# Earlier first load of gathered rows, gates moved behind the experts, exponentials on VectorE, third norm behind the first GELU

## The chip, the cores and the metric

The kernel runs on one core of a Trainium2 chip. Its time is the device time of one launch in microseconds (us). The engines named below are TensorE (PE in the profile, PEld for its weight loads), VectorE (DVE), ScalarE (ACT), GpSimd (POOL) and SyncE (SP, whose queue issues plain transfers).

## What is computed

There are 4 sequences of 512 tokens of width 128, so 2048 tokens in 16 tiles of 128. Cut to what matters:

```python
x = L0_attn_x
x = x + _layernorm(attn(_layernorm(x)))      # circular convolution, decay over time, circular correlation
x = x + _layernorm(ffn(_layernorm(x)))

def ffn(xt):                                  # 8 experts, 2 per token
    probs = softmax(xt @ router_w)
    top_p, top_i = top_k(probs, 2)
    for e in range(8):
        gate_e = sum(where(top_i == e, top_p, 0))
        out = out + gate_e[:, None] * (gelu(xt @ w1[e]) @ w2[e])
```

The gate multiplies an expert's output row, so it may be applied before the two rows of a token are added, wherever they are.

## The kernel before

**Front stage.** Sequence by sequence (s = 0 to 3), TensorE transposes the tokens, runs them through the mixing matrix and through the decay matrix. VectorE adds the residual (`x1`), picks the two best experts of each token (`choose`), finds each token's row in its expert's region (`find_slots`, semaphore `slots_done`), finishes the standard deviations of the third norm by Newton steps (`one_over_std`), scales the logit differences (`exponents`, which writes `ldr`) and makes the gates (`gates(s)`, semaphore `gates_done`). ScalarE computes the exponentials (`exps`) and the normed rows (`normed(s, half)`, semaphore `n3_done`: two tiles each, then a copy for the second expert).

**Dispatch.** GpSimd writes the normed rows of 16 tiles, twice each (k = 0, 1), to `slots` in DRAM with 32 indirect transfers, called dispatches 0 to 31 below. Within each half sequence the order is k = 0 of both tiles, then k = 1 of both. So dispatch 10 is the last of tiles 0 to 4, dispatch 11 the last of tile 5, dispatch 16 the first of tile 8, dispatch 23 the last of tile 11, and dispatch 24 the first of tile 12. A row has 128 elements, its address and its gate.

**Experts.** 39 blocks of 128 gathered rows are computed in an order in which a block is loaded once it is certain to be full. `early_table(b)` and `late_table` on VectorE count which blocks are full after how many tiles (`EARLY_PHASES`, `LISTED`); they write `block_row` and `block_expert`, in three stretches: blocks 0 to 8, 9 to 16, 17 to 38. SyncE reads the table and loads blocks as `xg`, behind `wait_dispatched(i)` for the `READY_TILES`: blocks 0 to 4 after 6 tiles, 5 to 8 after 8 tiles, 9 to 16 after 12 tiles, the rest after 16. The loop on TensorE is, for each i: `turn_rows(i + 2)` (a transpose of `xg`), `up(i + 1)`, `down(i)`. ScalarE's loop is `rows_out(i + 2)` (copies the transposed rows out of PSUM), a part of `normed` if `NORMED_AT` names i, `gelu(i + 1)`, and the eviction of `y` of block i if it is in `EVICT_ACT` (blocks 0 to 8 and 30 to 38; VectorE has 9 to 29). `up` needs `rows_out`, `down` needs `gelu`. The order on each engine is the order in which the code is written. Ahead of the loop TensorE issues products on zeros (`warm_up`), 20 after the last decay product and 12 after `ranks(2)`; `ranks(3)` stands in the loop at `RANKED_AFTER`.

**End.** GpSimd sends blocks 0 to 36 back to `returned` in DRAM by 37 indirect transfers (returns 0 to 36), behind its dispatches. SyncE loads them as `yk` in 5 pieces: pieces 0 and 1 (tiles 0 to 7) after return 24, piece 2 (tiles 8 to 11) after return 30, pieces 3 and 4 later. VectorE adds the two rows of each token, takes the statistics, norms and adds the residual, pieces 0 to 2 with `put_together`, `early_one_over_std`, `finish`, and then pieces 3 and 4, whose rows get their gates there (`gated_together`).

Of the kernel before, what the change touches and what calls it, by code (L numbers as in the profile page):

```python
# [5 lines left out]
P = 128  # L6
D = 128
SEQS, SEQ = 4, 512
# [21 lines left out]
ROW = D + 2  # L30
ADDR, GATE = D, D + 1
# [13 lines left out]
EARLY_PHASES = (6, 8, 12)  # L45
LATE_PHASES = (8, 12, 14, 15, 16)
LISTED = (2, 3)
# [4 lines left out]
READY_TILES = (6, 8, 12, 16)  # L52
READY_STEPS = (full_blocks(6), FIRSTS[1], FIRSTS[2], BLOCKS)
# [23 lines left out]
RANKED_AFTER = 3  # L77
# [3 lines left out]
GROUP = 8  # L81
NORMED_AT = ((2, 1, 0), (3, 0, 4), (3, 1, 5))
GATED_SEQS = 3
# [9 lines left out]
def build(nc, x_in, keys_in, scalars_in, router_in, w1_in, w2_in, out, slots, returned):  # L93
    ctx = ExitStack()
    with ctx:
# [33 lines left out]
        sel = [sb(f"sel{i}", [P, K, P]) for i in range(len(KEPT))]  # L129
# [37 lines left out]
        ex = sb("ex", [P, SEQS, CHUNKS, E])  # L167
        esum = sb("esum", [P, SEQS, CHUNKS])
        einv = sb("einv", [P, SEQS, CHUNKS])
# [11 lines left out]
        gate1 = sb("gate1", [P, CHUNKS])  # L181
# [20 lines left out]
        seg_times = sb("seg_times", [P, STEPS[2], LATE_SEGS])  # L202
        step_blk = sb("step_blk", [P, STEPS[2]])
# [87 lines left out]
        ldr_done = sem("ldr_done")  # L291
        exp_done = sem("exp_done")
# [86 lines left out]
        def _(sp):  # L379
# [20 lines left out]
            found = rows_at(block_row, range(0, READY_STEPS[0]))  # L400
            wait_dispatched(0)
            load_blocks(found)
            found = rows_at(block_row, range(READY_STEPS[0], READY_STEPS[1]))
            wait_dispatched(1)
            load_blocks(found)
            sp.wait_ge(table_done[1], 2)
            found = rows_at(block_row, range(READY_STEPS[1], READY_STEPS[2]))
            wait_dispatched(2)
# [5 lines left out]
            found = rows_at(block_row, range(READY_STEPS[2], READY_STEPS[2] + GROUP))  # L414
            sp.wait_ge(spare_padded, 16)
            sp.wait_ge(padded, 16 * E)
            wait_dispatched(3)
            load_blocks(found)
            for first in range(READY_STEPS[2] + GROUP, BLOCKS, GROUP):
                load_blocks(rows_at(block_row, range(first, min(first + GROUP, BLOCKS))))  # L420
# [14 lines left out]
        def _(pool):  # L435
# [35 lines left out]
            pool.memset(rows[:, CHUNKS * GATED_SEQS:, :, GATE], 1.0).then_inc(consts, 1)  # L471
# [30 lines left out]
            pool.wait_ge(consts, 8)  # L502
# [33 lines left out]
        def _(act):  # L536
# [4 lines left out]
            act.activation(dtmp[:, 0:1], scalars[:, 1:2], ACT.Exp, scale=-1.0).then_inc(dexp_done, 1)  # L541
            def turned(s):
# [19 lines left out]

            def exps(s):
                act.wait_ge(ldr_done, s + 1)
                act.activation(ex[:, s, :, :], ldr[:, s, :, :], ACT.Exp).then_inc(exp_done, 1)
# [27 lines left out]
            exps(0)  # L593
# [3 lines left out]
            exps(1)  # L597
# [21 lines left out]
            exps(2)  # L619
            normed(2, 0)  # L620
            rows_out(0)
            rows_out(1)
            act.activation(warm[:], scalars[:, 0:1], ACT.Gelu_apprx_tanh)
            gelu(0)
            for i in range(BLOCKS):
# [7 lines left out]
                if i in EVICT_ACT:  # L633
                    act.wait_ge(down_mm, i + 1)
                    act.activation(y[i][:], y_ps[i % 2][:, 0:D], ACT.Copy, scale=xg[i][:, GATE:GATE + 1]) \  # L635
                        .then_inc(y_by_act, 1)
# [5 lines left out]
            exps(SEQS - 1)  # L642
# [163 lines left out]
        def _(dve):  # L806
# [176 lines left out]
            def exponents(s):  # L983
# [3 lines left out]
                dve.tensor_tensor(out=ldr[:, s, :, :], in0=ldif[:, s, :, :],  # L987
                                  in1=rstd3(s).unsqueeze(2).broadcast_to(full), op=ALU.mult).then_inc(ldr_done, 1)
# [5 lines left out]
            def gates(s):  # L994

                dve.wait_ge(exp_done, s + 1)
                at = then(dve.tensor_reduce(out=esum[:, s, :], in_=ex[:, s, :, :], axis=AX.X, op=ALU.add))
                yield
                passed(at)
                at = then(dve.reciprocal(einv[:, s, :], esum[:, s, :]))  # L1000
                yield
                passed(at)
                if s < GATED_SEQS:
                    dve.tensor_copy(rows[:, of_seq(s), 0, GATE], einv[:, s, :]).then_inc(gates_done, 1)
                second = rows[:, of_seq(s), 1, GATE] if s < GATED_SEQS else gate1[:]
                dve.tensor_tensor(out=second, in0=ex[:, s, :, 1], in1=einv[:, s, :], op=ALU.mult) \
                    .then_inc(gates_done, 1)
                yield

            def early_table(b):  # L1010
# [4 lines left out]
                new = slice(1, 3) if b == 0 else slice(3, 4)  # L1015
# [3 lines left out]
                counted = cums[:, 1, 1::2, :] if b == 0 else cums[:, 2, CHUNKS - 1:, :]  # L1019
# [119 lines left out]
            run(spread(1, 1))  # L1139
            run(exponents(0))  # L1140
            run(find_slots(0))
            run(gates(0))
# [15 lines left out]
            for s in range(1, SEQS):  # L1158
# [7 lines left out]
                if s < GATED_SEQS:  # L1166
                    run(exponents(s))
                    table = early_table(s - 1)
                    for _ in range(3):
                        next(table)  # L1170
                    run(gates(s))
                    run(table)
# [7 lines left out]
            run(exponents(SEQS - 1))  # L1180

            dve.wait_ge(table_done[2], 2)
            fetched = W1_BY_ACT + W1_AHEAD
            for i in EVICT_DVE:
# [6 lines left out]
            assert fetched == BLOCKS  # L1191
            for n, i in enumerate(KEPT):
                dve.wait_ge(xg_loaded[i], 16)
                dve.tensor_tensor(out=sel[n][:], in0=last_addr[:], op=ALU.is_equal,
# [20 lines left out]
            def gated_together(i):  # L1215
# [3 lines left out]
                for t in range(first, end):  # L1219
                    c = t - CHUNKS * (SEQS - 1)  # L1220
                    dve.tensor_scalar(yk[:, t, 0:D], yk[:, t, 0:D], einv[:, SEQS - 1, c:c + 1], None, ALU.mult) \
                        .then_inc(yk_gated, 1)
                for t in range(first, end):
                    c = t - CHUNKS * (SEQS - 1)
                    dve.wait_ge(yk_gated, c + 1)
                    sent = dve.scalar_tensor_tensor(out=ff[:, t, :], in0=yk[:, t, D:2 * D], scalar=gate1[:, c:c + 1],
# [3 lines left out]
            def last_together():  # L1230

                c = CHUNKS - 1
# [3 lines left out]
                                         scalar=einv[:, SEQS - 1, c:c + 1], in1=ff[:, LAST_TILE, :],  # L1236
                                         op0=ALU.mult, op1=ALU.add).then_inc(last_sent, 1)
                dve.wait_ge(last_sent, 2)
                dve.scalar_tensor_tensor(out=ff[:, LAST_TILE, :], in0=sel_ps[1], scalar=gate1[:, c:c + 1],
# [49 lines left out]
            run(gates(SEQS - 1))  # L1289
            dve.wait_ge(gates_done, K * GATED_SEQS + 1)  # L1290
# [35 lines left out]
```

## Time and profile before

| what | value |
|---|---|
| median of 3 runs | 138.02 us (137.99 to 138.15) |
| profiled execution, whole | 137.12 us |
| its span in the profile | 135.4 us |
| TensorE busy | 113.6 us, 84% |
| VectorE busy | 88.5 us, 65% |
| ScalarE busy | 73.3 us, 54% |
| GpSimd busy | 85.0 us, 63% |
| mean granted TensorE clock | 0.953 of full speed |

The profiled execution lies 1.7 us above its span. Times in the profile are counted from the start of the span. The granted clock is full (2.4 GHz) where the profile says 1.00 and half (1.2 GHz) where it says 0.50.

### The profile page before, as it was taken

To read this page: it belongs to the slowest core of one execution; us is meant where nothing else is said; L and a number is where in the kernel's file an instruction comes from. 1 tells how busy PE (TensorE), PEld (TensorE's weight loads), DVE (VectorE), ACT (ScalarE), POOL (GpSimd) and SP (SyncE) were. 2 spreads that over 40 slices of the span, in tenths; PEclk is the share of its full clock that TensorE was granted. 3 is DMA by queue.
4 is the path that set the end of the run, shared out by engine and by line. 5 is a ranking of instruction groups with operands and counts; after the bars stand their busy time and mean duration, and the time that the engine had idled before them with its cause. 6 is when DMAs were issued, how large, how long until landed. Compare 5 with 4: busy or idle time off the path is not lost.

```text
span 135.4 us, 3478 instructions
## 1 busy us (share of the span) xinstructions
PE 113.6 (84%) x963; PEld 110.9 (82%) x963; DVE 88.5 (65%) x449; ACT 73.3 (54%) x192; POOL 85.0 (63%) x118
## 2 busy tenths in 40 slices
PE   6989998669739799999999999999999999990000
PEld 6989998469739699999999999999999999990000
DVE  0668798998999994489537563225431933899950
ACT  3053639734592985895546556665664556653000
POOL 5954737578777778478777877877876644520510
PEclk9999999999995999999999999999999999999655
DMA  2999990011113451155615464521118515139120
GB/s 22 269 353 407 386 320 16 20 44 61 63 41 96 120 118 64 39 139 143 179 58 147 114 153 122 149 72 44 58 58 212 180 37 198 34 107 273 37 78 0
DMA packets 19105, 17.03 MB, mean 126 GB/s; under 512 B 2368, under 2 KB 15936, under 8 KB 19088
## 3 DMA queue, kind: packets, MB, share of 16 engines
q1 hardware_dynamic: 14976, 11.33, 29.8%
q0 software_dynamic: 2240, 4.56, 10.1%
q10 hardware_dynamic: 1872, 0.92, 2.6%
q8 instruction: 9, 0.15, 0.4%
q14 instruction: 8, 0.07, 0.2%
HBM read 10.07 MB, written 6.73 MB: 124 GB/s over the span
## 4 chain that ended last, share of the span: by engine, by line
PE 58%; DVE 25%; DMA 5%; ACT 4%; issue 4%; DVEq 0%; ACTq 0%
PE ret_ps L776 20%; PE u_ps L764 11%; PE ret_ps L764 11%; PE ret_ps L652 4%; PE ret_ps L687 3%; DVE yk L1277 3%; DMA yk<-returned_dram 3%; DVE st L847 2%; PE u_ps L671 2%; PE ret_ps L685 2%; DMA returned_dram<-y,xg 2%; PE xt_ps L747 2%; PE u_ps L747 2%; DVE st L1202 1%; DVE x L861 1%
## 5 line engine op out<-in xcount | busy, mean ns | idle before, releaser
L527 POOL DMA_INDIRECT returned_dram<-y,xg x37 | 36.0, 972 | 16.2 <-issue 6.7
L776 PE MATMUL ret_ps<-w,hid_t 128*128 x312 | 41.2, 275 | 0.0
L507 POOL DMA_INDIRECT slots_dram<-rows,slot_of x32 | 31.7, 990 | 12.6 <-issue 9.0
L776 PEld LDWEIGHTS ret_ps<-w,hid_t 128*128 128x128 f32 x312 | 38.0, 192 | 0.1
L764 PE MATMUL u_ps<-xg_t,w_now 128*128 128x128 f32 x160 | 21.3, 276 | 0.7 <-ACT xg_t L610 0.7
L764 PE MATMUL ret_ps<-xg_t,w_now 128*128 128x128 f32 x152 | 20.3, 276 | 0.0
L764 PEld LDWEIGHTS u_ps<-xg_t,w_now 128*128 128x128 f32 x160 | 19.5, 192 | 0.9 <-issue 0.9
L1189 DVE TENSOR_SCALAR y<-ret_ps,xg 128x128 f32<-128x128 f32 x21 | 7.3, 350 | 19.2 <-PE ret_ps L776 18.0
L764 PEld LDWEIGHTS ret_ps<-xg_t,w_now 128*128 128x128 f32 x152 | 18.5, 192 | 0.0
L616 ACT ACTIVATE hid_t<-u_ps 128x512 f32<-128x512 f32 x20 | 11.9, 595 | 10.2 <-PE u_ps L764 10.2
L1155 DVE COPY w_now<-w 128x512 f32 x30 | 12.5, 438 | 6.7 <-issue 5.2
L616 ACT ACTIVATE hid_t<-ret_ps 128x512 f32<-128x512 f32 x19 | 11.3, 595 | 9.4 <-PE ret_ps L764 9.3
L687 PE MATMUL ret_ps<-nmx,decay_m 128*128 128x136 f32 x80 | 11.9, 279 | 0.0
L687 PEld LDWEIGHTS ret_ps<-nmx,decay_m 128*128 128x128 f32 x80 | 10.5, 190 | 0.0
L482 POOL TENSOR_SCALAR ve<-mv 128x4 f32<-128x4 f32 (+2 forms) x10 | 1.9, 193 | 13.0 <-DVE mv L1205 6.8
L490 POOL TENSOR_TENSOR rstd<-ve,minus_half 128x4 f32<-128x4 f32 (+2 forms) x10 | 9.1, 910 | 0.8
L635 ACT ACTIVATE y<-ret_ps,xg 128x128 f32<-128x128 f32 x18 | 6.6, 366 | 4.8 <-PE ret_ps L776 4.8
L652 PE MATMUL xt_ps<-warm_src 128*128 128x128 f32 x64 | 9.2, 313 | 0.0
L556 ACT ACTIVATE nmx<-u_ps,rstd 128x144 f32<-128x144 f32 x16 | 5.7, 378 | 6.3 <-PE u_ps L671 6.3
L652 PEld LDWEIGHTS xt_ps<-warm_src 128*128 128x128 f32 x64 | 8.9, 227 | 0.0
L847 DVE BATCH_NORM_STATS2 st<-x 128x6 f32<-128x128 f32 x32 | 7.6, 275 | 0.0
L652 PE MATMUL ret_ps<-warm_src 128*128 128x128 f32 x28 | 5.9, 408 | 1.1 <-DVE warm_src L824 1.1
(177 smaller groups left out, 187.3 us busy)
## 6 DMA issues: line engine op xcount, KB each, us to landing
xg<-slots_dram SPq DMA_DIRECT2D x39, 65.0 KB, 2.3
w<-w_dram SPq DMA_DIRECT2D x1, 2048.0 KB, 10.4
yk<-returned_dram SPq DMA_DIRECT2D x3, 512.0 KB, 5.0
x<-x_dram SPq DMA_DIRECT2D x4, 256.0 KB, 5.7
out_dram<-x ACTq DMA_DIRECT2D x3, 256.0 KB, 3.7
returned_dram<-y,xg POOLq DMA_INDIRECT x37, 2.8
slots_dram<-pads SPq DMA_DIRECT2D x8, 65.0 KB
slots_dram<-rows,slot_of POOLq DMA_INDIRECT x32, 2.3
```

The costliest lines, as they stand in the source:

```text
L490: pool.tensor_tensor(out=rstd[n][:, first:end], in0=ve[n][:, first:end], in1=minus_half[:, 0:end - first], op=ALU.pow).then_inc(rstd_done[ ...
L507: pool.indirect_dma_start(out=slots, out_offset=bass.IndirectOffsetOnAxis(ap=slot_of[:, t, k:k + 1], axis=0), in_=rows[:, t, k, :], in_off ...
L527: pool.indirect_dma_start(out=returned, out_offset=bass.IndirectOffsetOnAxis(ap=xg[i][:, ADDR:ADDR + 1].bitcast(I32), axis=0), in_=y[i][:] ...
L616: act.activation(hid_t[i % 2][:].rearrange("p c t -> p (c t)"), up_ps[i % 2], ACT.Gelu_apprx_tanh).then_inc(gelu_done, 1)
L635: act.activation(y[i][:], y_ps[i % 2][:, 0:D], ACT.Copy, scale=xg[i][:, GATE:GATE + 1]) \
L652: pe.matmul(where, warm_src[:], warm_src[:], start=True, stop=True)
L687: mm = pe.matmul(ret_of(s, c), decay_m[:, P * (c - b):P * (c - b + 1)], nmx[s % 2][:, b, 0:WD], start=False, stop=b == c)
L764: mm = pe.matmul(up_ps[i % 2][:, P * c:P * (c + 1)], w1_now[i % W1_DEEP][:, P * c:P * (c + 1)], xg_t[i % 2][:], start=True, stop=True)
L776: mm = pe.matmul(y_ps[i % 2][:, 0:D], hid_t[i % 2][:, c, :], w2[:, bass.ds(e, 1), c, :].rearrange("p a f -> p (a f)"), start=c == 0, stop= ...
L847: dve.bn_stats(st[n][:, t, :], src).then_inc(stats_done[n], 1)
L1155: dve.tensor_copy(w1_now[i % W1_DEEP][:], w1[:, bass.ds(e, 1), :].rearrange("p a f -> p (a f)")) \
L1189: dve.tensor_scalar(y[i][:], y_ps[i % 2][:, 0:D], xg[i][:, GATE:GATE + 1], None, ALU.mult) \
```

## The change

The gate column leaves the rows (130 to 129 elements). Dispatches no longer wait for gates. No exponential is left on ScalarE but the one of the decay, so the GELU table is loaded at the start. VectorE computes all exponentials at once by a polynomial, in 18 instructions of two per eviction from block 18 on, into arrays over `nmx`, and then three instructions for the gates of all tiles; pieces 0 to 2 are multiplied by their gates when they come back. Blocks are released after 5, 6, 7 and 8 tiles (3, 2, 2, 2 blocks) instead of after 6 and 8 (5, 4). The first half of sequence 2's third norm goes from ahead of `rows_out(0)` to iteration 0, behind `gelu(0)`; the halves of sequence 3 go from iterations 4 and 5 to 6 and 7; `ranks(3)` from 3 to 4. The core of the diff:

```diff
-EARLY_PHASES = (6, 8, 12)
+EARLY_PHASES = (5, 6, 7, 8, 12)
-LISTED = (2, 3)
+LISTED = (4, 5)
-READY_TILES = (6, 8, 12, 16)
+READY_TILES = (5, 6, 7, 8, 12, 16)
-RANKED_AFTER = 3
+RANKED_AFTER = 4
-NORMED_AT = ((2, 1, 0), (3, 0, 4), (3, 1, 5))
-GATED_SEQS = 3
+NORMED_AT = ((2, 0, 0), (2, 1, 1), (3, 0, 6), (3, 1, 7))
+EXP_FROM = 18
...
             for s in range(SEQS):
                 pool.wait_ge(slots_done, s + 1)
-                if s < GATED_SEQS:
-                    pool.wait_ge(gates_done, K * (s + 1))
...
             act.activation(dtmp[:, 0:1], scalars[:, 1:2], ACT.Exp, scale=-1.0).then_inc(dexp_done, 1)
+            act.activation(warm[:], scalars[:, 0:1], ACT.Gelu_apprx_tanh)
...
-            exps(2)
-            normed(2, 0)
             rows_out(0)
             rows_out(1)
-            act.activation(warm[:], scalars[:, 0:1], ACT.Gelu_apprx_tanh)
             gelu(0)
...
-            run(exponents(0))
             run(find_slots(0))
-            run(gates(0))
+            run(exponents(0))
...
                 for n, part in enumerate((720, 120, 24, 6, 2, 1)):
                     passed(at)
                     at = then(dve.scalar_tensor_tensor(out=exp_q[(n + 1) % 2], in0=exp_q[n % 2],
                                                        scalar=1.0 / part, in1=exp_r[0], op0=ALU.add, op1=ALU.mult))
                     yield
...
+                if i >= EXP_FROM:
+                    next(exponentials, None)
+                    next(exponentials, None)
                 dve.wait_ge(down_mm, i + 1)
-                dve.tensor_scalar(y[i][:], y_ps[i % 2][:, 0:D], xg[i][:, GATE:GATE + 1], None, ALU.mult) \
-                    .then_inc(y_by_dve, 1)
+                dve.tensor_copy(y[i][:], y_ps[i % 2][:, 0:D]).then_inc(y_by_dve, 1)
...
                 dve.wait_ge(yk_loaded[i], 16)
+                pair = yk[:, first:end, :].rearrange("p t (k d) -> p t k d", k=K)
+                dve.tensor_tensor(out=pair, in0=pair, op=ALU.mult,
+                                  in1=gate[:, first:end, :].unsqueeze(3).broadcast_to([P, end - first, K, D])) \
+                    .then_inc(yk_gated, end - first)
+                dve.wait_ge(yk_gated, end)
                 dve.tensor_tensor(out=ff[:, first:end, :], in0=yk[:, first:end, 0:D], in1=yk[:, first:end, D:2 * D],
```

ScalarE, from the last of its 9 weight copies (`w_now`) to the second GELU (`hid_t`), before:

```order
L603 ACTIVATE w_now<-w 128x512
L565 ACTIVATE ex<-ldr 128x32
L576 ACTIVATE rows<-x,shift,root 128x128 x2
L580 ACTIVATE rows<-rows 128x2x128
L610 ACTIVATE xg_t<-xt_ps 128x128
L610 ACTIVATE xg_t<-u_ps 128x128
L623 ACT_TABLE_LOAD
```

and the same place of the changed kernel:

```order
L600 ACTIVATE w_now<-w 128x512
L607 ACTIVATE xg_t<-xt_ps 128x128
L607 ACTIVATE xg_t<-u_ps 128x128
L613 ACTIVATE hid_t<-u_ps 128x512
L607 ACTIVATE xg_t<-xt_ps 128x128
L575 ACTIVATE rows<-x,shift,root 128x128 x2
L579 ACTIVATE rows<-rows 128x2x128
L613 ACTIVATE hid_t<-ret_ps 128x512
```

The exponential, the table load and the norm (`rows`) have left the way to the first `xg_t` and the first GELU; the norm now stands behind that GELU.

VectorE, at one piece that comes back (`yk`), before:

```order
L1194 TENSOR_TENSOR sel<-last_addr,xg 128x256 x2
L1211 TENSOR_TENSOR yk<-yk 128x4x128
L1202 BN_STATS st<-yk 128x6 x4
L1205 BN_AGGR mv<-st 128x2 x4
L1211 TENSOR_TENSOR yk<-yk 128x4x128
```

and in the changed kernel:

```order
L1215 TENSOR_TENSOR seg_past<-last_addr,xg 128x256 x2
L1233 TENSOR_TENSOR yk<-yk,gate 128x1024
L1237 TENSOR_TENSOR yk<-yk 128x4x128
L1223 BN_STATS st<-yk 128x6 x4
L1226 BN_AGGR mv<-st 128x2 x4
```

Each of the pieces 0 to 2 has one more instruction over 1024 elements ahead of its addition.

## Rows read from the trace of the kernel before

**Rows 1.** The page: chain by engine; costliest groups, VectorE's evictions (count, busy, mean ns, idle before)

```profile
PE 58%; DVE 25%; DMA 5%; ACT 4%; issue 4%; DVEq 0%; ACTq 0%
...
L1189 DVE TENSOR_SCALAR y<-ret_ps,xg 128x128 f32<-128x128 f32 x21 | 7.3, 350 | 19.2 <-PE ret_ps L776 18.0
```

**Rows 2.** The chain that ended last, in order: start us, us, what

```profile
45.51 1.13 PE u_ps L764 x8
...
107.42 2.23 DMA returned_dram<-y,xg
...
113.70 0.70 DVE yk L1211
```

**Rows 3.** ScalarE's timeline: start, us, engine, line, operation [idle before]

```profile
45.10 0.26 ACT L610 ACTIVATE xg_t<-xt_ps 128x128 f32<-128x128 f32 x1
...
45.55 1.28 ACT L623 ACT_TABLE_LOAD   x1
...
46.95 0.58 ACT L616 ACTIVATE hid_t<-u_ps 128x512 f32<-128x512 f32 x1
...
55.74 0.88 ACT L576 ACTIVATE rows<-x,shift,root 128x128 f32<-128x128 f32 x2
```

**Rows 4.** GpSimd's timeline: third norm's square root, dispatches and a return

```profile
22.33 1.01 POOL L490 TENSOR_TENSOR rstd<-ve,minus_half 128x4 f32<-128x4 f32 x1
25.02 1.12 POOL L507 DMA_INDIRECT slots_dram<-rows,slot_of  x1 [1.69 <-ACT rows L576]
...
39.15 0.95 POOL L507 DMA_INDIRECT slots_dram<-rows,slot_of  x1 [0.30 <-issue]
...
45.62 0.95 POOL L507 DMA_INDIRECT slots_dram<-rows,slot_of  x1 [0.47 <-issue]
...
54.45 0.96 POOL L507 DMA_INDIRECT slots_dram<-rows,slot_of  x1 [0.30 <-issue]
57.02 0.96 POOL L507 DMA_INDIRECT slots_dram<-rows,slot_of  x1 [1.60 <-ACT rows L576]
...
60.80 1.77 POOL L507 DMA_INDIRECT slots_dram<-rows,slot_of  x1 [0.30 <-issue]
...
102.29 0.96 POOL L527 DMA_INDIRECT returned_dram<-y,xg  x1 [0.30 <-issue]
```

**Rows 5.** SyncE's queue, first loads of blocks 0 and 9

```profile
41.64 0.38 SPq L397 DMA_DIRECT2D xg<-slots_dram  x1
...
56.98 4.30 SPq L397 DMA_DIRECT2D xg<-slots_dram  x8
```

**Rows 6.** VectorE's timeline: first gates, two tables

```profile
23.37 0.19 DVE L997 TENSOR_REDUCE esum<-ex 128x4 f32<-128x32 f32 x1 [0.16 <-ACT ex L565]
...
23.95 0.18 DVE L859 TENSOR_TENSOR lr<-ret_ps,rstd 128x32 f32<-128x32 f32 x1
...
33.88 0.30 DVE L1045 TENSOR_TENSOR list_past<-list_end,step_no 128x135 f32<-128x135 f32 x1
...
60.67 1.06 DVE L1103 TENSOR_TENSOR seg_past<-seg_end,step_no 128x880 f32<-128x880 f32 x1
```

**Rows 7.** TensorE by stretches: us, busy (instructions), granted clock, DMA, GB/s

```profile
27.05:30.46 3.41, 2.16 (x25) 1.00 0.14 44
...
37.28:40.70 3.42, 1.15 (x16) 0.99 0.14 46
40.70:44.11 3.41, 3.41 (x18) 0.51 0.38 96
```

**Rows 8.** TensorE's timeline: `ranks(2)`, then transposes of blocks 0, 8 and 9

```profile
39.55 0.19 PE L694 MATMUL rank_ps<-picks,below 128*128 128x32 bf16 x1 [3.08 <-DVE picks L902]
...
44.32 0.30 PE L747 MATMUL xt_ps<-delta,xg 128*128 128x128 f32 x1
...
58.88 0.30 PE L747 MATMUL xt_ps<-delta,xg 128*128 128x128 f32 x1
...
60.99 0.30 PE L747 MATMUL u_ps<-delta,xg 128*128 128x128 f32 x1
```

More of the change, by code:

```diff
@@ L51 @@
 MOST = max(STEPS[2], EARLY_STEPS)
-READY_TILES = (6, 8, 12, 16)
-READY_STEPS = (full_blocks(6), FIRSTS[1], FIRSTS[2], BLOCKS)
+READY_TILES = (5, 6, 7, 8, 12, 16)
+READY_STEPS = tuple(full_blocks(tiles) for tiles in READY_TILES[:-1]) + (BLOCKS,)
 PIECES = ((0, 4), (4, 8), (8, 12), (12, 14), (14, 16))
@@ L202, in build @@
         seg_times = sb("seg_times", [P, STEPS[2], LATE_SEGS])
+        sel = [seg_past[:].rearrange("p n s -> p (n s)")[:, K * P * n:K * P * (n + 1)]
+               .rearrange("p (k d) -> p k d", k=K) for n in range(len(KEPT))]
         step_blk = sb("step_blk", [P, STEPS[2]])
@@ L596, in _ @@
             scaled(3)
-            exps(1)
             normed(1, 0)
@@ L986, in exponents @@
                 passed(less[s])
-                dve.tensor_tensor(out=ldr[:, s, :, :], in0=ldif[:, s, :, :],
-                                  in1=rstd3(s).unsqueeze(2).broadcast_to(full), op=ALU.mult).then_inc(ldr_done, 1)
+                then(dve.tensor_tensor(out=ldr[:, s, :, :], in0=ldif[:, s, :, :],
+                                       in1=rstd3(s).unsqueeze(2).broadcast_to(full), op=ALU.mult))
                 yield
@@ L1001, in gates @@
                 yield
                 passed(at)
[L1003 to L1007, printed above, removed]
+                at = then(dve.scalar_tensor_tensor(out=exp_r[0], in0=exp_k, scalar=-LN2_HIGH, in1=flat,
+                                                   op0=ALU.mult, op1=ALU.add))
@@ new lines, in gates @@
+                yield
+                passed(at)
+                at = then(dve.scalar_tensor_tensor(out=exp_r[1], in0=exp_k, scalar=-LN2_LOW, in1=exp_r[0],
+                                                   op0=ALU.mult, op1=ALU.add))
+                yield
+                passed(at)
+                at = then(dve.tensor_scalar(exp_r[0], exp_r[1], -0.5, 0.5, ALU.max, ALU.min))
+                yield
+                then(dve.tensor_scalar(exp_scale.bitcast(I32), exp_k, 127.0, float(1 << 23), ALU.add, ALU.mult))
@@ new lines, in gates @@
+                yield
+                passed(at)
+                at = then(dve.tensor_scalar(exp_q[0], exp_r[0], 1.0 / 5040, None, ALU.mult))
+                yield
+                for n, part in enumerate((720, 120, 24, 6, 2, 1)):
+                    passed(at)
+                    at = then(dve.scalar_tensor_tensor(out=exp_q[(n + 1) % 2], in0=exp_q[n % 2],
+                                                       scalar=1.0 / part, in1=exp_r[0], op0=ALU.add, op1=ALU.mult))
+                    yield
@@ new lines, in gates @@
+                passed(at)
+                at = then(dve.scalar_tensor_tensor(out=ex[:].rearrange("p t e -> p (t e)"), in0=exp_q[0], scalar=1.0,
+                                                   in1=exp_scale, op0=ALU.add, op1=ALU.mult))
+                yield
+                passed(at)
+                at = then(dve.tensor_reduce(out=esum[:], in_=ex[:], axis=AX.X, op=ALU.add))
+                yield
+                passed(at)
+                at = then(dve.reciprocal(einv[:], esum[:]))
+                yield
@@ L1008, in gates @@
+                passed(at)
+                dve.tensor_tensor(out=gate[:], in0=ex[:, :, 0:K], in1=einv[:].unsqueeze(2).broadcast_to([P, TILES, K]),
+                                  op=ALU.mult).then_inc(gates_done, 1)
                 yield
@@ L1165, in _ @@
                 run(one_over_std(s - 1), find_slots(s))
[L1166 to L1172, printed above, removed]
+                run(exponents(s))
+                if s < SEQS - 1:
+                    run(early_table(s - 1))
             passed(steps[0])
@@ L1179, in _ @@
             late_table()
-            run(exponents(SEQS - 1))
             dve.wait_ge(table_done[2], 2)
             fetched = W1_BY_ACT + W1_AHEAD
+            exponentials = gates()
             for i in EVICT_DVE:
```

87 lines of the change are left out of this document (40 added, 47 removed).

## The prediction

> **What bounds the kernel now.** I read the chain that ended last first, by engine and then in order of time. By engine it is TensorE for 58% and VectorE for 25% [rows 1]. In order of time it has three parts. Up to 43.9 us it is the front stage, the last half of it VectorE. Then ScalarE's half norm and the copy of block 0's rows lead to the first expert product at 45.51 [rows 2], and TensorE works without a gap to block 30. At 107.42 the chain leaves TensorE: return 30 takes 2.23, SyncE loads piece 2, and VectorE starts on it at 113.70 and is busy to the end [rows 2]. So an earlier end of the last block is worth nothing by itself; what counts is when return 30 starts, and how long VectorE's tail is. The reader should then look at the timelines of ScalarE [rows 3], GpSimd [rows 4] and SyncE [rows 5] around the start of the blocks, since those three feed TensorE, and at VectorE and TensorE ahead of it [rows 6 to 8].
>
> **The first dispatch.** Dispatch 0 starts at 25.02 [rows 4]. The gates behind which it waits are ready when VectorE goes on at 23.95 [rows 6]; with 0.1 for the last of them to end that is 0.98 from release to start. Without gates it waits for `slots_done`, which VectorE gives ahead of 23.37, less the 0.15 of `exponents`: 23.07. GpSimd is itself free at 23.34 (22.33 + 1.01) [rows 4]. By 23.07 + 0.98 the start is 24.05, by 23.34 and a queue gap of 0.30 it is 23.64; I take 24.05, as the long gap is what this first one showed. All of 0 to 15 move 0.97 earlier.
>
> **First load.** SyncE's first load follows dispatch 11 by 41.64 - 39.15 = 2.49 [rows 4, 5]. Now it follows dispatch 10, one pitch earlier. The pitch is (54.45 - 45.62) / 7 = 1.26 [rows 4], so dispatch 10 is at 39.15 - 1.26 - 0.97 = 36.92, the load at 39.41, and the transpose, 44.32 - 41.64 = 2.68 behind it [rows 5, 8], at 42.1. More, shorter groups cost SyncE two more reads of the table. TensorE's products of the blocks before hide them, about 2 us a block (60.99 - 58.88 [rows 8]), so I cost them at nothing, with a gain excluded; without that cover it would be as much as one block's 2 per read.
>
> **TensorE ahead of it.** VectorE drops four small instructions for each of the first two sequences: 23.37 to 23.95 is 0.58 [rows 6]. After the first it has to wait for GpSimd's 23.34, so it gains 0.53, after the second 0.58. The first table grows from 135 to 279 elements in three instructions. At (1.06 - 0.30) / (880 - 135) = 1.02 ns an element [rows 6] that is 0.15 each, 0.45. `ranks(2)` goes from 39.55 to about 38.9, and TensorE's idle time ahead of it from 3.08 to 2.4 [rows 8]. Then come the 12 warm-up products. They are 24 passes. At half clock 18 of its instructions filled 3.41 [rows 7], 0.19 each or somewhat more; at full clock half of that makes 2.3 to 2.8, so they end by 41.9, just ahead of block 0. In the profile they ran mostly at half clock (0.51 from 40.70 on), behind a stretch in which TensorE was busy 1.15 of 3.42; a stretch with 2.16 of 3.41 was followed by full clock [rows 7]. The same stretch would now hold 1.8, nearer to the second. So I take full clock; at half clock they end at 43 to 43.5 and block 0 starts 1.0 to 1.3 later.
>
> **Start of the blocks.** From transpose to `up(0)` ScalarE's copy takes about 0.3 + 0.4 (45.10 to 45.51 is the second part [rows 2, 3]): `up(0)` at 42.8, 2.7 earlier. The half norm (0.88 for two tiles and a copy [rows 3]) is no longer ahead, nor is the table load of 1.28 [rows 3], which moves into the idle time of the start. `gelu(0)` follows `up(0)` by 1.15, at 43.95 instead of 46.95 [rows 3]. The half norms in iterations 0 and 1, 1.3 each, lie beside 2 us of products per block and cost TensorE nothing, though with little to spare.
>
> **Block 9.** Its load waits for dispatch 23, and that hangs on dispatch 16, whose rows are now normed behind `gelu(0)`: 43.95 + 0.6 (GELU) + 0.15 (copy) + 0.44 (one tile) = 45.1. From a norm's end to the dispatch is 57.02 - (55.74 + 0.44) = 0.84 [rows 3, 4]. So dispatch 16 starts at 45.9, where it was 45.62 [rows 4]: it does not move. Nor does the load at 56.98 [rows 5], which becomes 57.2, with its transpose at 59.2 to 59.9. TensorE would be there at 60.99 - 2.7 = 58.3 [rows 8]. It waits 1 to 1.5, and of the 2.7 about 1.5 remain. This is what is late next.
>
> **GpSimd's queue.** Dispatch 24 waits for the norm that is now in iteration 6. ScalarE gets there at 58.88 - 2.7 + 0.45 = 56.6 (the transpose of block 8 [rows 8] and its copy), the first tile is done at 57.05, and dispatch 24 starts at 57.9, 0.87 later than 57.02 [rows 4]. From there on the queue never waits: before, return 27 started at 102.29 with no wait beyond the usual 0.30 [rows 4], so return 30 could have started at 102.29 + 3 x 1.26 = 106.07, and started at 107.42 for want of its block. Now its block is ready at 107.42 - 1.5 = 105.9, and the queue arrives at 106.07 + 0.87 = 106.95. GpSimd sets return 30, and of 1.5 only 0.47 is left.
>
> **Stretched transfers.** Dispatch 27 took 1.77 instead of 0.96; it began at 60.80, while VectorE's comparison of 880 elements ran from 60.67 for 1.06 [rows 4, 6]. It will probably meet the same comparison again. The new multiplication by gates for piece 0 starts when that piece has come back. Return 24 starts at 102.29 - 3.78 + 0.87 = 99.4, takes 2.2 like return 30, and a load 4.0 (113.70 - 109.65 [rows 2]), which makes 105.7 to 106; return 30 may start in the middle of it, 1.2 long; the 1.2 or the 0.8 of dispatch 27 bound the delay from above, nothing from below. I take 0.3 for it and for the exponentials together. The Trainium skill, SBUF — State Buffer, section "SBUF: two separate sides", says that VectorE and GpSimd share a port pair as an exclusive lock, which a VectorE instruction takes in a two-port mode, or with two inputs in SBUF against a GpSimd operation that reads SBUF. By it the multiplication and ten of the exponential instructions would each hold back a transfer that starts in them. Dispatch 27 agrees with it; weight copies of one input beside returns show no stretch.
>
> **Exponentials and evictions.** 18 instructions on 128 elements, at about 0.3 (135 elements [rows 6]), two per block, are 0.6 a block. VectorE waits 18.0 in all for TensorE ahead of its 21 evictions [rows 1], 0.86 each, so they are hidden; without that idle time each would delay the eviction, and so `down` two blocks on, by up to 0.3. The narrower row and plain copies for evictions I cost at nothing, as the block's products hide them.
>
> **Tail.** Pieces 0 and 1 get 1.25 more each in VectorE's idle time ahead of 113.70: nothing. Piece 2's multiplication lies on the path: 1024 elements, from 880 at 1.06 [rows 6], are 1.20, with the wait for its result 1.25. Against it go the three gate instructions of sequence 3 between pieces 2 and 3; the same ones of sequence 0, with one more, take 0.58 from 23.37 to 23.95 [rows 6], and I take 0.6. The tail grows by 0.63.
>
> **Sum.** -0.47 (return 30) + 0.3 (stretch) + 0.63 (tail) = +0.46 on the span of 135.4, or on 137.12 of the profiled execution. The median of the runs shown is 138.02, 0.9 above that execution; I put the same difference on it: 138.5.
>
> **Rivals.** (1) *Faster: the queue isn't the limit.* If dispatch 24 starts before 57.15, because ScalarE reaches the norm in iteration 6 earlier, return 30 comes early enough to pay for the tail: -1.34 + 0.63 = -0.7, and if TensorE is 1.8 ahead -1.2; 137.3, down to 136.9. For it: the gap of 1.60 ahead of dispatch 24 now [rows 4] shows there is room. Against it: the norm stands two iterations later. (2) *Dispatch 27 isn't stretched*: the queue gains 0.81, and the sum is -0.35, 137.7; for it, the two need to miss each other by half a microsecond only; against it, both move by about the same time. (3) *No change*: no stretch by the multiplication, +0.16, or half the gain of (1); 138.1. (4) *Half clock in the warm-ups*: block 0, `gelu(0)`, dispatches 16 and 24 all come 1.1 later, return 30 too; +1.5, 139.5. For it: the row with half clock [rows 7]. Against it: less idle time. (5) *The exponentials hold the returns*: ten instructions of 0.3 delay the queue by their length, up to 3, of which 1.3 in the middle; 139.8. The page named above is what would make it so. Against it: it asks that each meets a start.
>
> **How the numbers follow.** A measurement here can tell 0.2% (0.28 us) from no change. Chances: my forecast (138.3 to 138.9) 0.29, rival 1 0.24, rival 2 0.10, rival 3 0.20, rival 4 0.12, rival 5 0.05. The forecast and rivals 4 and 5 are slower: 0.46. Rival 3 is the same: 0.20. Rivals 1 and 2 are faster: 0.34. The range goes from rival 1's lower end, 136.9, to rival 4's 139.5 and leaves out rival 5 and parts of 1 and 4.
>
> **What would show it.** Right: first expert product near 42.8; TensorE idle for 1 to 1.5 ahead of block 9's transpose, near 59.5; dispatch 24 near 57.9; returns 25 to 30 at the bare pitch of 1.26; `yk` multiplied in about 1.2. Wrong: no idle time at block 9, returns that wait for evictions at 30, half clock between 39 and 43, or a dispatch 24 ahead of 57.

## The result, and the profile after

The changed kernel takes 139.5 us (median of 4 runs, 139.05 to 140.89), the kernel before beside it 138.0 (136.97 to 138.15). The ratio is 1.0154, with a 95% interval of 1.011 to 1.0198: it is slower by 1 to 2%. The forecast of 138.5 had the direction and a third of the size. The profiled execution took 139.05 us with a span of 137.2, 1.8 above the span of before. Everything below is read against that 1.8. The profiled execution is the fastest of the four, so it stands for the change at its best.

The page of the changed kernel, in the same columns as [rows 1]: the chain by engine, then three groups.

```profile
DVE 32%; POOL 28%; PE 16%; issue 14%; DMA 5%; ACT 2%; DVEq 0%; ACTq 0%
...
L528 POOL DMA_INDIRECT returned_dram<-y,xg x37 | 37.1, 1003 | 12.4 <-issue 10.4
L510 POOL DMA_INDIRECT slots_dram<-rows,slot_of x32 | 31.4, 980 | 14.6 <-issue 7.9
L1209 DVE COPY y<-ret_ps 128x128 f32<-128x128 f32 x21 | 6.1, 289 | 14.2 <-PE ret_ps L768 14.2
```

TensorE held 58% of the chain before [rows 1] and holds 16% now; GpSimd holds 28%. So what leads up to return 30 is no longer TensorE's products but GpSimd's row of transfers. The same thing in GpSimd's own timeline, with the idle time in brackets: dispatches 0, 16, 23, 24 and 26, then returns 29, 30 and 32.

```profile
24.31 1.12 POOL L510 DMA_INDIRECT slots_dram<-rows,slot_of  x1 [0.62 <-ACT rows L575]
...
46.41 0.95 POOL L510 DMA_INDIRECT slots_dram<-rows,slot_of  x1 [1.98 <-ACT rows L575]
...
55.24 0.96 POOL L510 DMA_INDIRECT slots_dram<-rows,slot_of  x1 [0.30 <-issue]
59.34 0.97 POOL L510 DMA_INDIRECT slots_dram<-rows,slot_of  x1 [3.14 <-ACT rows L575]
...
61.87 1.44 POOL L510 DMA_INDIRECT slots_dram<-rows,slot_of  x1 [0.30 <-issue]
...
106.99 0.96 POOL L528 DMA_INDIRECT returned_dram<-y,xg  x1 [0.30 <-issue]
108.26 1.13 POOL L528 DMA_INDIRECT returned_dram<-y,xg  x1 [0.30 <-issue]
...
110.95 1.66 POOL L528 DMA_INDIRECT returned_dram<-y,xg  x1 [0.30 <-issue]
```

Dispatch 24 waits 3.14 for normed rows and starts at 59.34, 2.32 later than before [rows 4]. From it to return 30 no transfer waits for anything but the bare 0.30: 48.92 us for 38 of them, 1.29 each. Return 30 starts at 108.26, 0.84 later than before [rows 2], where it had waited 0.69 for its block.

The rows that dispatch 24 waits for come from ScalarE. Its timeline shows the first GELU with the norm of sequence 2 behind it, and the transposed rows of block 8 with the first norm of sequence 3 behind them.

```profile
44.48 0.60 ACT L613 ACTIVATE hid_t<-u_ps 128x512 f32<-128x512 f32 x1 [1.14 <-PE u_ps L756]
...
45.13 0.88 ACT L575 ACTIVATE rows<-x,shift,root 128x128 f32<-128x128 f32 x2
...
57.91 0.27 ACT L607 ACTIVATE xg_t<-xt_ps 128x128 f32<-128x128 f32 x1
58.07 0.88 ACT L575 ACTIVATE rows<-x,shift,root 128x128 f32<-128x128 f32 x2
```

One tile of the norm is done at 58.07 + 0.44, and the dispatch follows 0.83 behind. ScalarE isn't busy ahead of 57.91; it stands at this point of its program because TensorE transposes block 8 only at 57.53. TensorE's timeline: `ranks(2)`, the transpose and the first product of block 0, the second product of block 1, and the transposes of blocks 8 and 9.

```profile
39.61 0.19 PE L686 MATMUL rank_ps<-picks,below 128*128 128x32 bf16 x1 [3.36 <-DVE picks L894]
...
42.59 0.27 PE L739 MATMUL xt_ps<-delta,xg 128*128 128x128 f32 x1
...
43.32 1.13 PE L756 MATMUL u_ps<-xg_t,w_now 128*128 128x128 f32 x8 [0.35 <-ACT xg_t L607]
...
48.31 1.15 PE L768 MATMUL ret_ps<-w,hid_t 128*128 x8 [0.64 <-DVE x L853]
...
57.53 0.27 PE L739 MATMUL xt_ps<-delta,xg 128*128 128x128 f32 x1
...
59.48 0.33 PE L739 MATMUL u_ps<-delta,xg 128*128 128x128 f32 x1
```

The first product is 2.19 earlier than before, 43.32 against 45.51 [rows 2], but block 8's transpose only 1.35, 57.53 against 58.88 [rows 8]. In between, `down(1)` waited 0.64 for VectorE. VectorE's timeline has what it waited for, the residual of sequence 3; further down, piece 2 (multiplication, addition).

```profile
47.05 1.12 DVE L853 SCALAR_TENSOR_TENSOR x<-ret_ps,root,x 128x128 f32<-128x128 f32 x4
...
114.80 1.22 DVE L1233 TENSOR_TENSOR yk<-yk,gate 128x1024 f32<-128x1024 f32 x1 [0.91 <-DMA yk<-returned_dram]
116.13 0.69 DVE L1237 TENSOR_TENSOR yk<-yk 128x512 f32<-128x512 f32 x1
```

Piece 2 starts 1.10 later than before (114.80 against 113.70 [rows 2]): 0.84 from return 30, the rest in the transfer and its load (6.54 from one start to the other, 6.28 before). VectorE's last instruction ends at 132.38, 17.58 behind that start, against 130.54 and 16.84 before. So the 1.8 of the span is 0.84 (return 30 starts later) + 0.26 (transfer and load) + 0.74 (VectorE's tail). Of the 0.26, 0.17 is return 30's own length: 1.13, where it took 0.96.

The late row of transfers reached TensorE a second time. Block 17 is the first that is loaded after all 16 tiles, so its load waits for dispatch 31, which starts at 68.67, where it was 66.66. The load is issued at 73.68, where it was 70.59. TensorE's transpose of block 17, then ScalarE's eviction of block 30:

```profile
75.69 0.33 PE L739 MATMUL u_ps<-delta,xg 128*128 128x128 f32 x1 [0.80 <-DMA xg<-slots_dram]
...
106.28 0.28 ACT L629 ACTIVATE y<-ret_ps 128x128 f32<-128x128 f32 x1 [0.30 <-PE ret_ps L768]
```

That eviction was at 106.78 before: of the 2.19 that TensorE was ahead at its first product, 0.50 is left at block 30. It is still about 1.4 earlier than return 30 needs it, so here this wait costs nothing.

### The profile page after: what moved, and what is told of

It is laid out like the page before. It is cut to its first block, busy times and chain, and to the rows that moved or that the text cites. A ratio compares the mean times of both kernels' runs of the same rounds, so it can differ in the third digit from the quotient of the medians.

```text
span 137.2 us, 3481 instructions
## 1 busy us (share of the span) xinstructions
PE 112.1 (82%) x963; PEld 109.5 (80%) x963; DVE 94.5 (69%) x454; ACT 69.9 (51%) x187; POOL 85.8 (63%) x117
## 4 chain that ended last, share of the span: by engine, by line
DVE 32%; POOL 28%; PE 16%; issue 14%; DMA 5%; ACT 2%; DVEq 0%; ACTq 0%
POOL returned_dram L528 21%; POOL slots_dram L510 5%; PE ret_ps L644 5%; DVE st L839 4%; PE ret_ps L768 3%; DVE yk L1300 3%; DMA yk<-returned_dram 3%; DVE x L853 3%; DVE mv L843 2%; DMA returned_dram<-y,xg 2%; PE ret_ps L679 2%; POOL rstd L493 1%; DVE st L1223 1%; PE ret_ps L756 1%; PE u_ps L756 1%
## 5 line engine op out<-in xcount | busy, mean ns | idle before, releaser
L528 POOL DMA_INDIRECT returned_dram<-y,xg x37 | 37.1, 1003 | 12.4 <-issue 10.4
L1209 DVE COPY y<-ret_ps 128x128 f32<-128x128 f32 x21 | 6.1, 289 | 14.2 <-PE ret_ps L768 14.2
L629 ACT ACTIVATE y<-ret_ps 128x128 f32<-128x128 f32 x18 | 5.0, 276 | 5.1 <-PE ret_ps L768 5.1
L644 PE MATMUL xt_ps<-warm_src 128*128 128x128 f32 x64 | 7.6, 276 | 0.0
L607 ACT ACTIVATE xg_t<-xt_ps 128x128 f32<-128x128 f32 x20 | 5.5, 276 | 3.7 <-PE xt_ps L739 2.7
L644 PEld LDWEIGHTS xt_ps<-warm_src 128*128 128x128 f32 x64 | 7.3, 192 | 0.0
```

The source lines that it names most:

```text
L528: pool.indirect_dma_start(out=returned, out_offset=bass.IndirectOffsetOnAxis(ap=xg[i][:, ADDR:ADDR + 1].bitcast(I32), axis=0), in_=y[i][:] ...
L644: pe.matmul(where, warm_src[:], warm_src[:], start=True, stop=True)
L1209: dve.tensor_copy(y[i][:], y_ps[i % 2][:, 0:D]).then_inc(y_by_dve, 1)
```

## The experiments

Each ran on a chip together with the kernel before. Three groups shared a chip and a median of before: 137.31, 137.37 and 137.91 us. Ratios are to the kernel before beside it, and it is the ratios that are compared below; half of an interval is 0.3 to 0.6%. Times inside a run are those of its one profiled execution.

**The change again.** No edit.

> The changed kernel as it is, so that the variants beside it have their own base. Theory Q (GpSimd's queue sets the end: the late third norm puts dispatch 24 at 59.3 us, and the queue then runs without a wait to return 30): 139.5, return 30 near 108.3 in the profile with the bare gap of 0.30 ahead of it. Theory C (half clock in the warm-up products of some executions): times that spread over 1 to 2 us, the slower ones with the lower mean clock.

Measured: 139.25 us (138.6 to 139.76, 6 runs), ratio 1.0124 (1.008 to 1.0167). This execution had half clock in the warm-ups. Its stretches of time (TensorE, its weight loads, VectorE, ScalarE, GpSimd, each busy us and count; then the granted clock):

```profile
39.00:41.00 2.00, 1.54 (x20) 1.55 (x21) 1.93 (x15) 2.00 (x5) 1.39 (x3) 1.00 0.26 41
41.00:44.00 3.00, 3.00 (x17) 2.94 (x15) 2.68 (x21) 0.42 (x1) 2.39 (x3) 0.50 0.67 160
```

and TensorE's first product and block 9, with dispatch 24 of GpSimd:

```profile
44.59 1.13 PE L756 MATMUL u_ps<-xg_t,w_now 128*128 128x128 f32 x8 [0.25 <-ACT xg_t L607]
61.00 0.33 PE L739 MATMUL u_ps<-delta,xg 128*128 128x128 f32 x1 [1.39 <-DMA xg<-slots_dram]
...
59.35 1.11 POOL L510 DMA_INDIRECT slots_dram<-rows,slot_of  x1 [1.88 <-ACT rows L575]
```

Here TensorE starts 1.27 later than in the execution above and doesn't meet the residual. It comes to block 8 at 57.55, the same, so dispatch 24 is at 59.35, the same, and return 30 at 108.89. Dispatch 16, behind `gelu(0)`, moves to 47.68, and block 9's transpose waits 1.39 for its load and comes at 61.00, where it was 60.99 before [rows 8]: nothing is left of TensorE's lead. The clock doesn't order the six executions: the fastest (138.6) had the lowest mean clock, 0.939, the slowest (139.76) had 0.945.

**More products to keep the clock.**

```diff
-WARMING_AGAIN = 20
+WARMING_AGAIN = 32
```

> The changed kernel with 32 instead of 20 warm-up products after the last decay product, so that TensorE idles about 0.6 instead of 3.4 ahead of ranks of sequence 2. Theory C: no stretch of half clock near 40 us, the slowest executions fall to the fastest, median 139.0 or less and a spread under 0.5. Rival: the spread comes from elsewhere and stays, median 139.5.

Measured: 139.32 us (138.45 to 141.02, 6 runs), 1.0119 (1.0057 to 1.018). The clock stayed full from 39 to 46, the first product was at 42.91, and yet the time is that of the change, and the spread is no smaller. So the first account of the expectation missed and its rival held. Dispatch 24 of GpSimd, then piece 0's multiplication on VectorE:

```profile
58.78 1.15 POOL L510 DMA_INDIRECT slots_dram<-rows,slot_of  x1 [2.96 <-ACT rows L575]
...
109.20 1.23 DVE L1233 TENSOR_TENSOR yk<-yk,gate 128x1024 f32<-128x1024 f32 x1 [4.22 <-DMA yk<-returned_dram]
```

Return 30 was at 108.32. In this execution piece 0 also came back late, and pieces 0, 1 and 2 then followed each other without a gap, piece 2 at 115.69. Half clock occurs, but it is not what makes the change slow.

**Sequence 3's norm one iteration earlier.**

```diff
-NORMED_AT = ((2, 0, 0), (2, 1, 1), (3, 0, 6), (3, 1, 7))
+NORMED_AT = ((2, 0, 0), (2, 1, 1), (3, 0, 5), (3, 1, 6))
```

> The changed kernel with the halves of sequence 3's third norm one iteration earlier, in 5 and 6. Theory Q: dispatch 24 starts 1.9 earlier, near 57.5, return 30 too, up to the time at which block 30 is ready: -1.9, about 137.6. Theory T (the longer tail and TensorE's wait for the residual make the loss, the queue only follows): dispatch 24 moves, the time does not, 139.5.

Measured: 138.96 us (137.98 to 140.42, 6 runs), 1.0137 (1.0085 to 1.0189). The profiled execution, at half clock, was at its lower end: dispatch 24 no longer waits (57.57, 0.30), and return 30 is at 107.44 and waits for its block again, with a span of 136.2. One iteration takes the queue back to where dispatch 16 puts it (47.46), and no further. In the median the gain over the change doesn't show: theory Q expected 137.6, and the other five executions took 138.68 to 140.42. This run alone doesn't bear the queue out, and why only one of its executions was fast stays open.

**Only sequence 3's norm, and `ranks(3)`, where they were.**

```diff
-RANKED_AFTER = 4
+RANKED_AFTER = 3
-NORMED_AT = ((2, 0, 0), (2, 1, 1), (3, 0, 6), (3, 1, 7))
+NORMED_AT = ((2, 0, 0), (2, 1, 1), (3, 0, 4), (3, 1, 5))
```

> The changed kernel with only sequence 3's half norms back in iterations 4 and 5 and the ranks at 3; sequence 2's first half stays behind the first GELU. Theory Q: dispatch 24 follows 23 at the bare pitch near 57.6, block 9's rows are late as before (transpose near 61), return 30 waits for its block near 107.4; 138.3, half of the loss. Rival (the late norms of sequence 3 make the whole loss): 137.5.

Measured: 138.48 us (136.91 to 139.46, 12 runs), 1.0025 (0.999 to 1.0061). GpSimd, dispatch 24 and return 30:

```profile
56.24 0.95 POOL L510 DMA_INDIRECT slots_dram<-rows,slot_of  x1 [0.30 <-issue]
...
106.09 1.34 POOL L528 DMA_INDIRECT returned_dram<-y,xg  x1 [0.92 <-ACT y L629]
```

This is an execution of 137.04, near the lowest. Dispatch 24 is 3.1 earlier than in the change, and return 30 waits for its block once more. About 1.0 of the 1.2% is gone, which is more than the half that theory Q gave and nearer to its rival, the whole.

**Only sequence 2's first half where it was.**

```diff
-NORMED_AT = ((2, 0, 0), (2, 1, 1), (3, 0, 6), (3, 1, 7))
+NORMED_AT = ((2, 1, 0), (3, 0, 6), (3, 1, 7))
...
+            normed(2, 0)
             rows_out(0)
```

> The changed kernel with only sequence 2's first half norm back ahead of the first transposed rows; sequence 3's stay in iterations 6 and 7, ranks at 4. Theory Q: dispatch 16 starts near 44.5 and block 9 is no longer waited for, but dispatch 24 is still at 59.5 or later, the queue runs bare to return 30 near 108.7: no gain, 139.3. Rival (the half norm behind the first GELU makes the loss): 137.5.

Measured: 140.17 us (139.36 to 140.91, 6 runs), 1.0151 (1.0108 to 1.0194). Dispatch 16 is early (44.62), but the first product is at 44.98, block 8's transpose at 59.19, and dispatch 24 at 60.99 behind an idle time of 6.57. Return 30 is at 109.85. An early dispatch 16 is of no use while sequence 3's norm hangs on TensorE's arrival at block 8.

**The whole norm where it was.** Both edits above together, so that everything else of the change stays.

> The changed kernel with the third norm's places and ranks of sequence 3 as before (first half of sequence 2 ahead of the first transposed rows, sequence 3 in iterations 4 and 5, ranks at 3). Theory Q: dispatch 16 starts near 45 and dispatch 24 near 56.5 instead of 46.4 to 47.7 and 59.3; return 30 is near 107.0, set by its block; about 1.5 less, 137.8. Theory T: only the start of the blocks moves, 139.3.

Measured: 137.27 us (137.04 to 138.56, 12 runs), 1.0004 (0.9973 to 1.0035). Dispatch 24 is at 56.08 and return 30 at 106.28, 1.14 earlier than before; VectorE's end is at 130.68, where it was 130.54. The rest of the change gains 1.14 up to return 30. Between return 30 and piece 2 it loses 0.60 (6.88, before 6.28; return 30 took 1.34 here), and in the tail 0.68 (17.52, before 16.84), so nothing is left.

**The kernel before with the norm's new places alone.**

```diff
-RANKED_AFTER = 3
+RANKED_AFTER = 4
-NORMED_AT = ((2, 1, 0), (3, 0, 4), (3, 1, 5))
+NORMED_AT = ((2, 0, 0), (2, 1, 1), (3, 0, 6), (3, 1, 7))
...
             exps(2)
-            normed(2, 0)
```

> The kernel before with the third norm's new places alone (behind the first GELU and its table load; iterations 6 and 7; ranks at 4). Theory Q: dispatch 16 near 48, dispatch 24 near 60, return 30 near 109.5, 2 us slower than before with the tail unchanged, 139.4. Rival (the places are harmless without the rest of the change): 137.4.

Measured: 139.53 us (138.22 to 140.62, 12 runs), 1.0101 (1.0066 to 1.0135). GpSimd, dispatch 24 and return 30:

```profile
60.08 1.01 POOL L507 DMA_INDIRECT slots_dram<-rows,slot_of  x1 [2.10 <-ACT rows L576]
...
109.55 0.96 POOL L527 DMA_INDIRECT returned_dram<-y,xg  x1 [0.30 <-issue]
```

The new places of the norm and of `ranks(3)`, with no other part of the change, cost 1%, although the first product came 0.85 earlier (44.66). Piece 2 starts at 115.82, 2.12 later than before, and the tail behind it is 16.85, as before: the whole loss lies ahead of return 30.

**No multiplication of pieces 0 to 2.** The instruction at L1233 is taken out, its wait too.

```diff
-                dve.tensor_tensor(out=pair, in0=pair, op=ALU.mult,
-                                  in1=gate[:, first:end, :].unsqueeze(3).broadcast_to([P, end - first, K, D])) \
-                    .then_inc(yk_gated, end - first)
-                dve.wait_ge(yk_gated, end)
...
```

> The changed kernel without the multiplication of pieces 0 to 2 by their gates; this part of the computation is left out. Theory T: the tail is 1.3 shorter (the multiplication took 1.23 and 0.1 to the next), 138.2. If return 30 is also held back by the multiplication of piece 0, up to 0.2 more. Theory Q alone says nothing else.

Measured: 138.43 us (137.56 to 139.69, 12 runs), 1.0061 (1.0033 to 1.0089), 0.6% under the change. From piece 2's start to VectorE's end it is 16.18, where the change has 17.58 and before 16.84. The tail is 1.40 shorter, a little more than the 1.3 expected, but the median only 0.8: in this execution piece 2 started 7.07 behind return 30 (115.69 and 108.62), not 6.54.

**No exponentials.**

```diff
-                if i >= EXP_FROM:
-                    next(exponentials, None)
-                    next(exponentials, None)
...
-            run(exponentials)
+            dve.memset(gate[:], 0.5).then_inc(gates_done, 1)
```

> The changed kernel without the exponentials: the gates are set to 0.5, this part of the computation is left out. Theory E (two-input instructions of VectorE hold back the transfers that GpSimd issues): returns 8 to 20 lose their stretches of 0.1 to 0.2, return 30 comes up to 0.4 earlier, 138.9. Rival: no stretch belongs to them, 139.3.

Measured: 138.93 us (137.76 to 140.14, 12 runs), 1.0106 (1.0072 to 1.0141), inside the interval of the change run again (1.008 to 1.0167). Dispatch 24 is at 59.28 and return 30 at 108.40, as with them. The intervals don't tell a cost of 0.3 us from none.

**Gates applied in the addition.** The unscaled exponential of the better expert is 1, so a token's sum is the first row plus the second times one exponential, up to a factor that a norm takes out, if its epsilon is multiplied by the square of the sum of exponentials. The multiplication goes:

```diff
-                dve.tensor_tensor(out=pair, in0=pair, op=ALU.mult,
...
+                for t in range(first, end):
+                    dve.scalar_tensor_tensor(out=ff[:, t, :], in0=yk[:, t, D:2 * D], scalar=ex[:, t, 1:2],
+                                             in1=yk[:, t, 0:D], op0=ALU.mult, op1=ALU.add).then_inc(ff_done, 1)
```

> The changed kernel with a shorter tail: a token's rows are added as first + ratio x second, with the ratio the second exponential, in one instruction a tile; the division by the sum goes into the last norm, as 1e-5 times the square of the sum in place of 1e-5. Theory T: 2.05 per piece becomes 1.1, and pieces 3 and 4 lose 0.8, so -1.7, 137.6. Rival (the loads of piece 2 set its start so that the rest is hidden): under -0.8.

Measured: 137.2 us (136.59 to 138.18, 12 runs), 0.9972 (0.9943 to 1.0002), 1.5% under the change run again. Dispatch 24 is still at 59.26 and return 30 at 108.49; the tail from piece 2's start (114.81) is 15.82, 1.76 shorter than the change's and 1.02 shorter than before. So this is more than a cure of the tail's 0.74: it takes a part out that the kernel before also had.

**Both.** The addition with exponentials, and the whole norm where it was.

> Both of the two: shorter tail, and the third norm's places as before. If the two losses stand one behind the other, the gains add: -3.2 against the changed kernel, 136.1, 1.2 below the kernel before. If one hides the other, 137.0 or more.

Measured: 135.0 us (134.84 to 135.32, 6 runs), 0.9824 (0.9787 to 0.9861). It beats both kernels. Chain by engine, then return 30 of GpSimd and piece 2 of VectorE:

```profile
PE 55%; DVE 24%; DMA 8%; POOL 4%; issue 3%; ACT 1%; DVEq 0%; POOLq 0%
...
106.11 0.96 POOL L533 DMA_INDIRECT returned_dram<-y,xg  x1 [0.93 <-ACT y L635]
...
112.46 1.14 DVE L1236 SCALAR_TENSOR_TENSOR yk<-yk,ex 128x128 f32<-128x128 f32 x4 [3.06 <-DMA yk<-returned_dram]
```

TensorE has 55% of the chain again (58% before). The two effects add up: 1.2% for the norm (1.0124 to 1.0004) and 1.5% for the tail (1.0124 to 0.9972) make 2.7%, and from 1.0124 to 0.9824 it is 3.0, the same within the intervals. They lie one behind the other on the path, before and behind return 30.

## Why the prediction was right in direction and wrong in size

In the prediction's three terms, the span was to grow by -0.47 (return 30) + 0.3 (stretch) + 0.63 (tail) = 0.46. It grew by 0.84 + 0.26 + 0.74 = 1.84. The misses are 1.31, -0.04 and 0.11: nearly all of it is return 30.

**The step that failed is the term "GpSimd's queue".** It had dispatch 24 at 57.9, 0.87 later than before, and return 30 0.47 earlier. Dispatch 24 came at 59.34, 2.32 later, and return 30 0.84 later. From dispatch 24 on, the working held: 49.05 forecast to return 30, 48.92 measured, with no wait. So the miss of 1.31 at return 30 is the miss at dispatch 24, 1.44, less 0.13. That miss comes from three places, read from the rows above:

- The first product was at 43.32, not 42.8: 0.52, of which 0.36 is a late start of the whole program (below).
- The working carried the full lead of 2.7 from the first product to block 8 (13.37 between them, as before). The profile has 14.21: 0.84 more, of which 0.64 is the wait of `down(1)` for the residual of sequence 3, which VectorE makes from 47.05 on. Before it was made from 46.80 on, and TensorE came later than that.
- ScalarE's norm started 0.54 behind the transpose, not 0.45: 0.09.

The sum is 1.45, and the miss 1.44. The prediction knew that block 9 would limit the lead and used that for return 30's block, but took ScalarE's place in iteration 6 with the lead uncut.

At half clock the lead goes another way and the end is the same. In four experiments with the norm in the same iterations and half clock, the first product was at 44.35 to 44.59, block 8's transpose at 57.46 to 57.55 and dispatch 24 at 59.26 to 59.36. With full clock and more warm-ups dispatch 24 was at 58.78, still 0.9 later than forecast.

**A second step that failed** didn't set the end. Of TensorE's lead about 1.5 was to remain for block 30; 0.50 remained, as block 17 waited for dispatch 31 (above). The prediction followed the queue's delay to the returns and not to this load.

The experiments show what the places cost. With sequence 3's norm back in iterations 4 and 5 the loss falls from 1.2% to 0.25%, without it returning the kernel stays at 1.0151, and the norm's new places alone make the kernel before 1% slower. That the residual is what cut the lead is a reading of waits in three executions (0.64, 0.68 and 0.67); no kernel with an earlier residual was run.

**First dispatch**: 24.05 forecast, 24.31 measured. The whole program ran 0.36 later here from the first transposes on, which is more than the difference. **First load**: the transpose at 42.1 forecast, 42.59 measured.

**TensorE ahead, with full clock**: the profile of the change shows full clock, as forecast, but that was luck: nine experiments have the same program up to there, and in seven of them the granted clock from 41 to 44 was 0.50 to 0.63. `ranks(2)` was at 39.61, not at 38.9, and its idle time 3.36, not 2.4: 0.36 of the 0.7 is the late start of the whole program.

**Start of the blocks**: 1.16 from the first product to the GELU, 1.15 forecast. But **block 9**: TensorE was to wait 1 to 1.5. It waited 0.71 to 1.39 in the five other profiles that have the norm in the same iterations, and hardly in the profile of the change, where the residual had already taken 0.64. The prediction counted no idle time there among its own signs of being wrong. Dispatch 16 was forecast at 45.9 and came at 46.41, at half clock at 47.4 to 47.7.

**Stretched transfers**: 0.3 was taken for them. They were to come behind return 30, where the profile has 0.26. The 49.05 from dispatch 24 to return 30 held none, and 48.92 were measured: dispatch 26 took 1.44 where 1.77 was expected of one, and three returns took 1.08 to 1.14, beside weight copies (below) and not beside exponentials, which begin only at 82.18. Return 30 itself took 1.13 as the multiplication of piece 0 ran (107.33 to 108.56).

**Exponentials hidden**: right. Leaving them out changed nothing that can be told. They ran from 82.18 to 97.53 (14 instructions for the exponentials and 3 for the gates, 17 where the prediction says 18), VectorE still waited 14.2 for TensorE ahead of its evictions (L1209 above; 18.0 before), and each of the 12 returns that started in that time took 0.95 or 0.96. One of them started in the middle of an exponential instruction with two inputs (VectorE, then GpSimd):

```profile
84.12 0.27 DVE L997 SCALAR_TENSOR_TENSOR nmx<-nmx,ldr 128x128 f32<-128x128 f32 x1
...
84.28 0.96 POOL L528 DMA_INDIRECT returned_dram<-y,xg  x1 [0.30 <-issue]
```

So rival 5 fell, and for the reason that its own "Against it" gave: no return met an instruction long enough. It rested on the lock that the Trainium skill, SBUF — State Buffer, section "SBUF: two separate sides", describes for an instruction with two inputs in SBUF against a GpSimd operation that reads it. The long instructions agree with it (return 30 took 1.13 beside the multiplication of piece 0, 107.33 to 108.56); this row speaks neither for it nor against it, since only 0.11 were left of the instruction when the return began, and the other returns of that time had no more left of such an instruction. In the last section a transfer is longer only where more than about 0.12 were left.

**Tail**: 0.63 forecast, 0.74 measured. Without the multiplication it was 0.66 shorter than before, which is the three gate instructions that left, taken at 0.6.

**Rivals.** Rival 4 (half clock, 139.5) gives the measured number by another way. Half clock does occur, and costs dispatch 16 and block 9 what it said; but dispatch 24 stays at 59.35, and with the clock kept full the ratio is 1.0119. Rivals 1 to 3 fall with dispatch 24 at 59.3. Rival 2 was half right in its premise: dispatch 27 wasn't stretched, but dispatch 26 was, by 0.48.

**Open.** Executions of the change differ by 1 to 2 us. Half clock is one difference between them, the landing of piece 0's load another (below), the transfers that VectorE stretches a third (49.54 from dispatch 24 to return 30 in the change run again, 48.92 in the profile above); which executions take which, the runs don't tell. Differences of a few tenths of a per cent are below these intervals, so a term such as the stretch of 0.3 us shows in timelines alone. That sequence 3's norm one iteration earlier gained in one execution and not in the median is open too. The first result (1.0154) and its repetition (1.0124) lie within each other's intervals.

## What to carry to other kernels

An instruction placed in iteration n of a loop starts when its engine arrives at iteration n, whatever it needs; before putting it later, ask when the loop arrives there with every wait of the changed kernel in it, and what queue is behind it. A queue without slack, here 38 transfers at the bare pitch, carries a late start of its first member whole to its last. Two losses that lie before and behind the same point of the path add up, and so do their cures. The queue's delay also reaches every load that waits for one of its members, here block 17's.

## What the runs showed of the hardware

- The load of piece 0 (512 KB) was issued at 102.93 in the profile of the change and VectorE could go on at 107.33. With more warm-ups it was issued at 102.97 and VectorE went on at 109.20. Piece 2 started at 115.69, 0.8 later than the 114.9 that return 30 at 108.32 and the change's 6.54 would have given.
- A transfer by GpSimd takes 0.95 to 0.96 as a rule. One that began while VectorE was in the middle of a large multiplication, addition, comparison or weight copy was longer, by what was left of VectorE's instruction less 0.12 to 0.14:

| kernel, start of the transfer | left of VectorE's instruction | longer by |
|---|---|---|
| change, 108.26 (multiplication) | 0.30 | 0.17 |
| change, 110.95 (multiplication) | 0.83 | 0.70 |
| change, 61.87 | 0.62 | 0.48 |
| before, 60.80 | 0.93 | 0.81 |
| sequence 3's norm back, 107.99 (multiplication) | 1.04 | 0.92 |
| sequence 3's norm back, 106.09 (addition) | 0.51 | 0.38 |
| change, 71.20 (weight copy) | 0.26 | 0.12 |
| before, 69.30 (weight copy) | 0.25 | 0.11 |

Where VectorE's instruction began no more than 0.02 before the transfer, the transfer kept its 0.96 and VectorE's instruction was the longer one: the weight copy at 79.54 of before, beside the return at 79.56, took 0.48, where others take 0.42. Statistics didn't lengthen a transfer: with 0.18 left of them, the one at 109.69 of the change took 0.95.

- The prediction read that weight copies, with one input, beside returns show no stretch. The trace of before already has one, and the change too (before, then the change):

```profile
69.13 0.42 DVE L1155 COPY w_now<-w 128x512 f32 x1
69.30 1.07 POOL L527 DMA_INDIRECT returned_dram<-y,xg  x1 [0.30 <-issue]
...
70.56 0.90 DVE L1176 COPY w_now<-w 128x512 f32 x2
...
71.20 1.08 POOL L528 DMA_INDIRECT returned_dram<-y,xg  x1 [0.30 <-issue]
```

- TensorE's clock came out at either level from the same program. With 0.25 of 3 us busy from 36 to 39 and 1.39 of the next 2 it stayed full in the one execution; with 0.10 of 3 and 1.54 of 2 it was half from 41 on in the next; with 2.51 of 3 and 1.79 of 2 (more warm-ups) it stayed full.
